# Row maxima of four self-attention heads in one product of eight columns; opening, scratch layout and step order also changed

### What is the reference?

```python
def _L0_attn_ref(x, w_qkv, w_o):
    qkv = jnp.einsum('bsd,ed->bse', x, w_qkv)
    qkv = qkv.reshape(b, s, 3, H, HD).transpose(2, 0, 3, 1, 4)
    q, k, v = (qkv[0], qkv[1], qkv[2])
    scores = jnp.einsum('bhqd,bhkd->bhqk', q, k) * HD ** (-0.5)
    scores = jnp.where(causal, jnp.float32(-1000000000.0), scores)
    a = jax.nn.softmax(scores, axis=-1)
    ctx = jnp.einsum('bhqk,bhkd->bhqd', a, v)
    ...
x = x + _L0_attn_ref(_layernorm(x, axis=-1), L0_attn_w_qkv, L0_attn_w_o)
x = x + _L0_xattn_ref(_layernorm(x, axis=-1), ctx_2048, ctx_2048)
x = x + _L0_ffn_ref(_layernorm(x, axis=-1), L0_ffn_w1, L0_ffn_b1, L0_ffn_w2, L0_ffn_b2)
```

### What does the change do?

The maxima of four self heads go through one turn: eight columns (four heads, high and low part) become eight rows, two products per four heads where there were four per two heads. All four heads' queries get the same eight rows beneath them, and the keys of head i hold ones in rows 2i and 2i+1 of the eight and zeros in the others. ScalarE writes these key rows at the start, from a small tile that GpSimd makes. In the opening, GpSimd's fill of v_one waits for the first y, the value weights and values leave the start list, the turn of x comes ahead of the key weights, and ScalarE issues the six key transfers of the first chunk. The stores to scratch are contiguous and the loads from it strided, where it was the other way round. PLACES, LAST and FILLS have new numbers (FILLS had 120 products without a reader and has 124).

```diff
-        for j in range(un.heads // 2):
+        for j in range(2):
             place(un.u, f"{un.kind} max {j}", "max", un.u, j)
         for name in ("den", "spread"):
...
         place(0, name, name, 0)
+    place(0, "v_w", "v_w", 0)
+    place(0, "own v", "v", 0)
...
-    start = [("q_w", 0), ("k_w", 0), ("xt", 0), ("q", 0), ("k", 0), ("v_w", 0), ("v", 0)]
+    start = [("q_w", 0), ("xt", 0), ("k_w", 0), ("q", 0), ("k", 0)]
...
-        mx_part = sb("mx_part", [P, 2, 8, 2, 2], BF16)
+        mx_part = sb("mx_part", [P, 2, 2, 2, 8], BF16)
+        pick = sb("pick", [P, 4])
...
+            if un.kind == "self":
+                return q_own[MAXROW:MAXROW + 8, un.b % 2, 4 * j:4 * j + 4, un.c, :]
             of = slice(2 * j, 2 * j + 2)
-            if un.kind == "self":
-                return q_own[MAXROW:MAXROW + 2, un.b % 2, of, un.c, :]
             return cross("q", un.b)[MAXROW:MAXROW + 1, of, un.c, :]
...
+        def restack(eng, b, name, c=None):
+
+            if b >= 2:
+                eng.wait_ge(s["t_full"], units[2 * (b - 2) + 1].end)
+            st, of = {"q": q_own, "k": k_own}[name], slice(0, C) if c is None else c
+            done = s[name + "_first"] if c == 0 else s[name + "_stacked"][b]
+            if name == "q":
+                pieces = (("hi", q_hi, (0, 1, 2)), ("mid", q_mid, (3, 4)), ("lo", q_lo, (5,)))
+            else:
+                pieces = (("hi", k_hi, (0, 3, 5)), ("mid", k_mid, (1, 4)), ("lo", k_lo, (2,)))
+            for part, src, rows in pieces:
+                eng.wait_ge(s[f"{name}_{part}_ready"], b + 1)
+                for g in rows:
+                    eng.dma_start(st[g:MAXROW:SPREAD, b % 2, :, of], src[:, of]).then_inc(done, 16)
 
...
             def y2_store(b):
-                sp.wait_ge(s["y2_hi_ready"], b + 1)
-                sp.dma_start(regrouped(b, 0, "h d c f"),
-                             y2_hi[:].bitcast(F32)).then_inc(s["y2_out"][b], 16)
-                sp.wait_ge(s["y2_lo_ready"], b + 1)
-                sp.dma_start(regrouped(b, 1, "h d c f"),
-                             y2_lo[:].bitcast(F32)).then_inc(s["y2_out"][b], 16)
+                for n, (part, ready) in enumerate(((y2_hi, "y2_hi_ready"), (y2_lo, "y2_lo_ready"))):
+                    sp.wait_ge(s[ready], b + 1)
+                    sp.dma_start(scratch[b, n].rearrange("(p c) f -> p c f", c=C), part[:].bitcast(F32)).then_inc(s["y2_out"][b], 16)
 
             def y2_stack(b):
                 sp.wait_ge(s["y2_out"][b], 32)
                 cross_free(sp, b)
                 for g, part in enumerate((0, 0, 1)):
-                    sp.dma_start(cross("q", b)[g:MAXROW:3].bitcast(F32), regrouped(b, part, "d h c f")).then_inc(s["q2_in"][b], 16)
+                    sp.dma_start(cross("q", b)[g:MAXROW:3].bitcast(F32), scratch[b, part].rearrange("(h d c) f -> d h c f", d=R2, c=C)).then_inc(s["q2_in"][b], 16)
 
...
-                if name in ("q", "k"):
-                    restack(b, name, 0 if b == 0 else None)
+                if name == "q" or name == "k" and b >= 1:
+                    restack(sp, b, name, 0 if b == 0 else None)
                 if name == "k" and b == 0:
-                    restack(b, "q", 1)
-                    restack(b, "k", 1)
+                    restack(sp, b, "q", 1)
+                    restack(sp, b, "k", 1)
                     sp.wait_ge(s["own_ones_ready"], 1)
-                    sp.dma_start(k_own[MAXROW:MAXROW + 2, 1], k_own[MAXROW:MAXROW + 2, 0]).then_inc(s["own_ones_in"], 16)
+                    sp.dma_start(k_own[MAXROW:MAXROW + 8, 1], k_own[MAXROW:MAXROW + 8, 0]).then_inc(s["own_ones_in"], 16)
...
+            pool.affine_select(out=pick[:], in_=ones[:, 0:4], compare_op=ALU.is_ge, fill=0.0, base=-MAXROW,
+                               pattern=[[-2, 4]], channel_multiplier=1).then_inc(s["pick_step"], 1)
+            pool.wait_ge(s["pick_step"], 1)
+            pool.affine_select(out=pick[:], in_=pick[:], compare_op=ALU.is_ge, fill=0.0, base=MAXROW + 1,
+                               pattern=[[2, 4]], channel_multiplier=-1).then_inc(s["pick_ready"], 1)
...
             def split_max(un, j):
 
-                pool.wait_ge(s["mx_ready"], 4 * un.u + j + 1)
-                of = slice(2 * j, 2 * j + 2)
-                both = mx[:, un.u % 2, of, 0:2]
-                link(pool.tensor_copy(mx_part[:, un.u % 2, of, :, 0], both))
-                pool.tensor_tensor(mx_part[:, un.u % 2, of, :, 1], both, mx_part[:, un.u % 2, of, :, 0],
-                                   ALU.subtract).then_inc(s["mx_split"], 1)
+                pool.wait_ge(s["mx_ready"], 2 * un.u + j + 1)
+                both = mx[:, un.u % 2, 4 * j:4 * j + 4, 0:2]
+                parts = mx_part[:, un.u % 2, j].rearrange("p m (i n) -> p n i m", n=2)
+                link(pool.tensor_copy(parts[:, 0], both))
+                pool.tensor_tensor(parts[:, 1], both, parts[:, 0], ALU.subtract).then_inc(s["mx_split"], 1)
 
             inverse_root(0, 0)
-            pool.wait_ge(s["rstd_ready"], 1)
-            pool.memset(k_own[MAXROW:MAXROW + 2, 0], 1.0).then_inc(s["own_ones_ready"], 1)
-            pool.wait_ge(s["own_ones_ready"], 1)
+            pool.wait_ge(s["y1_ready"], 1)
             pool.memset(v_one[:], 1.0).then_inc(s["v_ones_ready"], 1)
...
-                    if name == "head" and u + 1 < NU and units[u + 1].kind == "self" and b % 2:
-                        split_max(units[u + 1], b // 2)
+                    if name == "head" and u + 1 < NU and units[u + 1].kind == "self" and b % 4 == 3:
+                        split_max(units[u + 1], b // 4)
...
-                act.activation(row(un, j), tile[0:2, :].rearrange("p (h t) -> p h t", h=2), ACT.Copy,
+                act.activation(row(un, j), tile[0:8, 0:256].unsqueeze(1).to_broadcast([8, 4, S]), ACT.Copy,
                                scale=-1.0).then_inc(gen_free[k % 2], 1)
...
+            act.wait_ge(s["pick_ready"], 1)
+            act.activation(k_own[MAXROW:MAXROW + 8, 0].rearrange("p (a r) c t -> p a r (c t)", r=4),
+                           pick[MAXROW:MAXROW + 8].unsqueeze(1).unsqueeze(3).to_broadcast([8, 2, 4, C * S]),
+                           ACT.Copy).then_inc(s["own_ones_ready"], 1)
...
                     high(b, "k", k_hi, "k_stacked", "k_hi_ready")
+                    if b == 0:
+                        restack(act, b, "k", 0)
...
-                if un.kind == "self" and i % 2 == 1:
+                if un.kind == "self" and i % 4 == 3:
                     dve.wait_ge(s["s_free"], h + 1)
-                    of = slice(i - 1, i + 1)
+                    of = slice(i - 3, i + 1)
                     dve.tensor_tensor(mx[:, un.u % 2, of, 1], mx[:, un.u % 2, of, 1], mx[:, un.u % 2, of, 2],
                                       ALU.max).then_inc(s["mx_ready"], 1)
...
-                rows = MAXROW + (2 if un.kind == "self" else 1)
+                rows = MAXROW + (8 if un.kind == "self" else 1)
...
-                if un and i < un.heads and i % 2 == 0:
-                    wait_gen_done(pe, ("max", u, i // 2))
+                if un and i < un.heads and i % (un.heads // 2) == 0:
+                    wait_gen_done(pe, ("max", u, i // (un.heads // 2)))
...
-                    of = (2 * step[2], 2 * step[2] + 1)
                     if un.kind == "self":
-                        pe.wait_ge(s["mx_split"], 4 * b + step[2] + 1)
-                        in_rows(step, [mx_part[:, b % 2, i, m, :] for i in of for m in range(2)], 2, identb)
+                        pe.wait_ge(s["mx_split"], 2 * b + step[2] + 1)
+                        in_rows(step, [mx_part[:, b % 2, step[2], m] for m in range(2)], 8, identb)
```

More of the change, by code:

```diff
@@ L53 @@
 PLACES = {
[L54 to L63, removed]
[3 rows of a table removed]
-}
@@ L69 @@
[L69 to L74, removed]
@@ L77 @@
-FILLS = {
-    ('q_w', None, 0): 2, ('k_w', None, 0): 2, ('xt', None, 0): 5, ('q', None, 0): 5, ('v_w', None, 0): 2,
-    ('v', None, 0): 7, ('xt', -1, 1): 1, ('head', -1, 0): 14, ('head', -1, 2): 4, ('head', -1, 3): 2,
-    ('head', -1, 4): 3, ('head', -1, 5): 2, ('max', -1, 0, 1): 2, ('max', -1, 0, 2): 3, ('spread', 16, 14): 2,
[3 rows of a table removed]
+    "v_w": (-1, -1.5), "own v": (-1, -1), "self max 0": (-1, 5.95), "self max 1": (0, 1.65), "xt": (-3, -2),
+    "q": (-3, 7.95), "k": (-2, 0.35), "v": (-2, 10), "first xt": (-1, 2.1), "first q": (0, -1.85),
@@ new lines @@
+    "first k": (0, -2), "first v": (-2, 5.15), "self value 0": (-2, 1.35), "self value 1": (-4, 1.5),
+    "self value 2": (6, 5.05), "self value 3": (1, 5.8), "cross value 0": (-2, 5.1),
+    "cross value 1": (-1, 0.45), "cross value 2": (3, 0.7), "cross value 3": (-3, 4.75),
+    "self sums": (-3, 4.15), "cross sums": (-1, 3), "cross max 0": (-1, 3.6), "cross max 1": (-1, 5.95),
+    "den": (2, 1.3), "spread": (2, 3.45), "cross den": (2, -2), "cross spread": (2, 0.3), "proj": (3, 9),
+    "norm2": (4, 5.85), "store2": (4, 2.55), "q2": (-2, 7), "ctx_hi": (-4, 4.4), "ctx_lo": (-4, 8.4),
```

(34 more changed lines are left out.)

### What did one profiled run look like?

One profiled execution on the slowest core, in us unless ns is written; L12 is line 12 of the kernel. 1 busy time (PEld: TensorE's weight loads), 2 busy tenths in 40 slices (PEclk: granted clock), 3 DMA queues, 4 the chain that ended last, 5 costly groups with the idle time before them and its releaser, 6 DMA issues.

```text
span 233.2 us, 5046 instructions
## 1 busy us (share of the span) xinstructions
PE 202.4 (87%) x1800; PEld 145.4 (62%) x1800; DVE 154.1 (66%) x344; ACT 150.6 (65%) x289; POOL 124.0 (53%) x302
## 2 busy tenths in 40 slices
PE   8399599899789999999966987877888998998985
PEld 6188478668567877777754765545554755555664
DVE  2919365654746389667916978987897985772651
ACT  2313644987898658787916635348796979814951
POOL 4940225724743477635612202484586668888881
PEclk9859889999999999999995899999999999999999
DMA  6903434661720064577136656024000000000011
GB/s 167 346 26 79 103 83 118 186 209 49 197 73 3 24 163 110 146 178 178 19 121 174 150 173 184 8 84 138 1 0 1 25 12 14 22 22 4 0 46 48
DMA packets 18637, 21.50 MB, mean 92 GB/s; under 512 B 2434, under 2 KB 15410, under 8 KB 18226
## 3 DMA queue, kind: packets, MB, share of 16 engines
q1 hardware_dynamic: 18612, 21.17, 32.3%
HBM read 8.52 MB, written 3.15 MB: 50 GB/s over the span
## 4 chain that ended last, share of the span: by engine, by line
PE 37%; DVE 20%; POOL 16%; ACT 9%; issue 7%; DMA 5%; SPq 3%; POOLq 0%; DVEq 0%; ACTq 0%
PE ps_g L1065 11%; PE ps_v L1182 5%; PE ps_s L1106 5%; DVE mx L897 5%; PE ps_g L1055 5%; PE ps_t L1133 4%; DVE y L864 4%; POOL sc L540 3%; PE ps_g L1077 3%; DMA ctx_raw<-in_ctx 3%; SPq L412 3%; PE ps_s L1112 2%; ACT probs L726 2%; ACT own_st L732 2%; POOL sc L539 2%
## 5 line engine op out<-in xcount | busy, mean ns | idle before, releaser
L726 ACT ACTIVATE probs<-ps_t 128x384 f32<-128x384 f32 (+1 forms) x96 | 46.4, 531 | 10.9 <-PE ps_t L1133 10.4
L894 DVE TENSOR_REDUCE mx<-ps_s 128x3 f32<-128x384 f32 x64 | 33.0, 551 | 22.0 <-PE ps_s L1112 22.0
L732 ACT ACTIVATE own_st<-ps_g 2x512 bf16<-2x512 f32 x32 | 18.5, 584 | 11.1 <-PE ps_g L1077 10.5
L525 POOL TENSOR_SCALAR_AFFINE_SELECT probs<-probs 128x512 f32<-128x512 f32 x32 | 20.6, 645 | 9.1 <-ACT probs L726 9.1
L1106 PE MATMUL ps_s<-own_st 96*128 96x256 bf16 (+1 forms) x128 | 21.8, 253 | 2.9 <-DMA own_st<-k_lo 2.6
L532 POOL TENSOR_TENSOR rstd<-var_e,root 128x2 f32<-128x2 f32 (+1 forms) x16 | 10.1, 628 | 26.3 <-DVE var_e L859 26.3
L897 DVE TENSOR_REDUCE mx<-ps_s 128x2 fp32r<-128x512 f32 x32 | 21.2, 683 | 1.5 <-PE ps_s L1106 1.3
L600 POOL CAST mx_part<-mx 128x4 bf16<-128x4 f32 x32 | 6.7, 210 | 28.2 <-DVE mx L902 27.4
L1133 PE MATMUL ps_t<-own_st 98*128 98x256 bf16 (+1 forms) x128 | 20.9, 247 | 0.0
L1182 PE MATMUL ps_v<-probs,v_one 128*32 128x256 f32 (+1 forms) x256 | 14.7, 343 | 4.2 <-POOL probs L525 4.2
L1112 PE MATMUL ps_s<-mask,identb 128*128 128x256 bf16 x64 | 18.1, 282 | 0.0
(11 more groups left out here) (147 smaller groups left out, 514.9 us busy)
## 6 DMA issues: line engine op xcount, KB each, us to landing
w_raw<-in_L_ffn_w SPq DMA_DIRECT2D x2, 1024.0 KB, 6.8
early_st<-scratch SPq DMA_DIRECT2D x6, 256.0 KB, 4.2
late_st<-scratch SPq DMA_DIRECT2D x6, 256.0 KB, 3.7
own_st<-k_hi SPq DMA_DIRECT2D x9, 128.0 KB, 2.4
own_st<-q_hi SPq DMA_DIRECT2D x9, 128.0 KB, 2.4
xs<-in_x SPq DMA_DIRECT2D x4, 256.0 KB, 5.6
ctx_raw<-in_ctx SPq DMA_DIRECT2D x8, 128.0 KB, 3.0
scratch<-y_hi SPq DMA_DIRECT2D x4, 256.0 KB
```

What stands on the lines that cost most here:

```text
L525: pool.affine_select(out=p, in_=p, compare_op=ALU.is_ge, fill=0.0, base=0, pattern=[[0, 2], [0, C], [1, P]], channel_multiplier=-1).then_i ...
L726: act.activation(prob(un, i), src, ACT.Exp, scale=SCALE1 if un.kind == "self" else SCALE2).then_inc(s["exp_done"], 1)
L732: act.activation(row(un, j), tile[0:2, :].rearrange("p (h t) -> p h t", h=2), ACT.Copy, scale=-1.0).then_inc(gen_free[k % 2], 1)
L894: dve.tensor_reduce(mx[:, un.u % 2, i, :], tile[:, P:512].rearrange("p (n k) -> p n k", n=3), AX.X, ALU.max).then_inc(s["s_free"], 1)
```

### How long did it take before?

| | us |
|---|---|
| median of 3 runs (lowest, highest) | 234.14 (233.96, 237.14) |
| the profiled execution, its own time | 234.96 |
| span of its trace | 233.2 |
| TensorE busy, products | 202.4 (87% of the span) |
| VectorE busy | 154.1 (66%) |
| ScalarE busy | 150.6 (65%) |
| GpSimd busy | 124.0 (53%) |
| chain that ended last: TensorE, VectorE, GpSimd, ScalarE, issue | 37%, 20%, 16%, 9%, 7% |

### Did it help?

Faster: a run takes 7.1% less time than it did.

The changed kernel takes 218.09 us (median of four runs, 217.66 to 220.92) against 234.75 us before (median of four): a ratio of 0.9293, 95% interval 0.9201 to 0.9384. That is 16.7 us less, and 6 us less than forecast. The profiled execution of the changed kernel took 220.92 us (span 219.2 us), about 3 us more than its other runs: TensorE's mean granted clock was 0.977 of full speed in it against 0.992, and most of the loss fell between 152 and 172.7 us (0.84 there).

What follows compares the result with a forecast made beforehand. The prediction took the non-overlapping opening and the TensorE-limited self stage as bounds: 234 - 4.8 (fill) - 2 (keys) - 5 (maxima) + 2 (costs) = 224 us, range 217.5 to 231.5.

Steps and rivals of the forecast that it cites:

- The fill held back until y: Opening: holding GpSimd's large fill until y is done brings y's two instructions from 5.58 to 0.8 us, about 4.8 us off.
- The key transfers issued by ScalarE: Opening: twelve transfers leave one queue at 0.6 to 0.7 us each; with ScalarE issuing the keys, 2 us off.
- Four heads to a turn: Self stage: removing 96 of 128 turns of maxima saves 9.2 us of TensorE's work, counted as 5 us off.
- The 2 us given back: Costs against the gains: ScalarE's fill of key rows, values moved into busy slots, maxima arriving four heads at a time.
- the way to slower: Self stage: maxima wait for two more heads, about a microsecond at all 16 groups, giving 238 us; slower had chance 0.06.

### Why was the prediction right in direction and 6 us short?

The main cause of the 16.7 us is not the maxima that the change is named after, but the opening, in which a large fill no longer holds up the first norm, and the new scratch layout. With the old order of steps and the two-head maxima, these two took the kernel from 234.63 us to 223.90 us, so 10.7 us came from them (the moved products without a reader came along and were not undone alone). In the traces 5.1 us of this lie in the opening, 1.2 in the self stage, whose first 5 us ran at a granted clock of 0.66 in the kernel before, and 5.5 in the cross stage. The four-head maxima brought about 6 us more (217.5 to 218.0 us in that same order at like clock), and the new order of steps nothing measurable (218.1 us).

**The fill held back until y: right, and worth more than its own length.** The forecast took 4.8 us off, reasoning that GpSimd's fills stretched y's two instructions from 0.8 to 5.6 us. They took 0.74 us in the changed kernel, and with the fills put back ahead of y they took 5.57 us again and the kernel 225.14 us, 7.0 us more. The fills are shown to be the cause: in that run y ended 0.15 us after the second fill. The forecast's ground for it was a misreading, though: the fills were not the only work of another engine beside y, since ScalarE copied weights beside it (1.09 us from 5.96 and again from 7.57 us) and TensorE worked too. The Trainium skill, SBUF — State Buffer, section "Who interferes with whom", says that VectorE in its two-port modes and GpSimd share a pair of ports as an exclusive lock. The trace agrees in that y is held for the fills' whole length (5.57 us beside fills of 3.51 and 1.83 us), not slowed by a share. What the forecast left out is TensorE: idle 3.4 us for y in the kernel before, it ran at a granted clock of 0.60 from 12 to 18 us, a mean between its two levels of 1.2 and 2.4 GHz, and the first eight products of queries cost 3.4 us of the chain. In the changed kernel the clock was 1.00 up to 16 us and the same products cost 1.7. With the fills put back, the stretch from the end of y to the high part of the queries took 6.6 us against 3.9, which covers what that run lost beyond y's own 4.8 us.

**The key transfers issued by ScalarE: no gain in any trace.** The forecast counted 2 us off, because twelve issues of 0.6 us stood on one queue. From the high part of the queries to the first scores the changed kernel needs 11.8 us, the one before 10.0; other executions with this opening need 9.9 to 12.6. The last key part was hardly issued sooner: 7.6 us after the high part of the queries, against 7.8 before. Six issues on ScalarE took 5.6 us (4.2 in the quickest execution), against 3.8 us for six on the one queue before. Behind them ScalarE's copy of the value weights started at 18.67 us, and TensorE's value product, which waited 4.0 us for it and then ran at a granted clock of 0.67, ended at 22.2 us, just ahead of the first scores. In the quickest execution, with the step order of before, TensorE waited 2.6 us, the clock stayed at 1.00, and the product took 1.99 us instead of 2.88. The step that failed is the belief that the issuing engine has nothing else to do. Moving the keys back alone was not tried, so how much of the 1.8 us lies in the issues, in the values' new place and in the clock stays open.

**Four heads to a turn: right in size, and most of it TensorE's work.** The forecast took 5 of 9.2 us of TensorE's work. With the old step order the change from two heads to four shortened the self stage by 5.2 us (83.3 to 78.1) and TensorE's work in it by 6.2. Doing the wide products four times over cost 3 us at like clock, but that put only 4.2 us of TensorE's work back, since eight products in a row overlap. So TensorE's work is worth 3 us at least, and some 4.5 us if it goes by the busy time (an estimate: 3 times 6.2 over 4.2). The remainder would come with having 16 hand-overs through GpSimd, TensorE and ScalarE instead of 32; no run separates it.

**The store to scratch: left out of the sum.** The forecast had no term for it, and this is the step that failed most. With the old layout put back alone the kernel took 222.86 us, 4.8 us more, of which the trace shows 3.5 us in the cross stage; in the old order of steps the cross stage gained 5.5 us with the new layout. In the kernel before, the store ran at 0.2 of the DMA engines and about 100 GB/s, and the readers of scratch were let go 6.8 us after its issue; the new one runs at 0.9, and they go after 2.7 us. The harm was done at one place: a context load issued right behind the store landed late, ScalarE stood 4.9 us in front of the copy of that context, with the exponentials behind it in its order, and TensorE stood 4.2 us for the values. In the changed kernel ScalarE does not wait there, and TensorE's longest wait for such values is 0.6 us.

**The 2 us given back and the way to slower: not seen, but for the values.** The forecast feared that maxima handed over four heads at a time would stand on the chain at 16 places (16 delays of a microsecond on 224 us would have made 240 us, not its 238). The scores run a unit ahead, ScalarE's waits for the turns fell from 10.5 to 5.0 us, and the loads of the transposed products waited 0.3 us in all for the rows. ScalarE's fill of the key rows (3.61 us) lay beside the arrival of the rows and the norm, and the first copy of weights came only 0.6 us later than before. The values did cost time, in the wait for their weights told above. That the 2 us which the keys did not bring and the 2 us held in reserve cancel in the sum is luck.

**The single costs do not add up.** Undone one at a time from the changed kernel, the maxima cost 10.7 us, the fills 7.0 and the store 4.8: 22.5 us together, where the whole change brought 16.7. Most of the excess is in the first: put back in the old order, the two-head maxima cost 6 us, in the new one 10.7, with TensorE idle 7.7 us in the self stage, against 4.5 in the old. An order fitted to one set of steps makes a part that is undone look dearer.

### What carries over to other kernels?

A chain entry that is far longer than its siblings on the same line (2.8 us against 0.41) deserves a look at what the neighbouring engine does in those very microseconds; a large fill that nobody needs yet can wait. A flat low DMA share during a transfer that someone waits for is a layout question: look at the outermost dimension of its access pattern, and look at which transfers and which engines' steps stand behind it. Two executions with the same mean clock are not alike for that: look in which stage each lost it, and whether behind a wait that the change made. Before crediting a gain to the headline of a change, undo its riders, and undo the headline in the old order as well as in the new one.

### What did the runs show of the hardware that was not expected?

- VectorE's y was held to the end of both fills, although by the profile its first instruction began 0.02 to 0.03 us ahead of the first fill (5.84 and 5.86 us before; 5.73 and 5.76 us in the run with the fills put back). The second fill was hardly longer for it: 1.83 us beside y and 1.80 us without it.
- An issue of a transfer does not always cost 0.6 us. With two queues issuing, ScalarE's six took 5.6 us, up to 1.74 us for one, and three of the other queue beside them 3.33 us where three took 1.90 us before. But two queues are not enough for it: in the run with the old step order ScalarE's last three took 1.9 us and the other queue's three beside them 1.90 us, and in the kernel before two issues of the one queue took 2.30 us where two took 1.25. What slows single issues no run here shows.
- The same wait did not always cost the same clock. In two executions with one opening and the old step order, TensorE stood 2.6 us for the value weights; in one it went on at a granted clock of 1.00 and the first scores started at 20.2 us, in the other at 0.61 from 18 to 20 us and 0.54 from 20 to 22, and they started at 21.9 us.
- ScalarE pays by elements in a row, not by rows: 2 x 512 took 0.58 us and 128 x 512 took 0.60 us, 8 x 1024 took 1.01 us and 8 x 4096 took 3.61 us.
